# A cross-attention and mixture-of-experts kernel: the order of its front rearranged on every engine, with extra multiplications by ones on TensorE

## What was changed

Every engine's program for the front is put in a new order. VectorE does the scores of batch b+1 ahead of `attend(b)`, `move_v(1)` and `pack(0)` change places, and the splits of the last two experts' w1 go behind `pack(1)`. GpSimd does the first norms of batches 0 to 2 first, and three of its six w1 splits after the scatters of batch 0. ScalarE's w1 roundings move behind the copies of the attention path, `move_keys` is cut in two, and the last two moves change places. TensorE does `fold_query(1)`, `score(1)` and `score(2)` earlier; the scores get banks 5, 4, 0 and 5, and since bank 0 is the back loop's, TensorE waits for batch 2's ranks and sums ahead of that loop. In the load queue, rows and columns of batches 1 and 2 go ahead of w1's first two parts. `stir(n)` multiplies a matrix of ones by ones n times with 512 columns each, into a bank that is written anew later: 5 times at the beginning, 3 before `fold_query(0)`, 3 before `score(0)`. The ones are set on VectorE instead of GpSimd.

```diff
         def sc_of(b):
-            return bank[4 + b % 2]
+            return bank[(5, 4, 0, 5)[b]]
...
             sp.dma_start(vb[:, 0:D], bv_row.to_broadcast([KEYS, D])).then_inc(s_bv, 16)
-            load_w1(0)
             load_rows(1)
             load_cols(1)
-            load_w1(1)
+            load_w1(0)
             load_rows(2)
             load_cols(2)
+            load_w1(1)
             load_w1(2)
-            load_w1(3)
             fill(0)
...
             load_cols(3)
+            load_w1(3)
             sp.dma_start(w2[:], w2_cols).then_inc(s_w2, 16)
...
             nc.gpsimd.memset(under[:], float(P)).then_inc(s_under0, 1)
-            nc.gpsimd.memset(ones_b[:], 1.0).then_inc(s_onesb, 1)
             nc.gpsimd.memset(pick[:], 0.0).then_inc(s_pad, 1)
...
             first_norm(0)
+            first_norm(1)
+            first_norm(2)
             split_w1(0)
             split_w1(1)
-            first_norm(1)
+            second_norm(0)
             split_w1(2)
-            split_w1(3)
-            first_norm(2)
-            second_norm(0)
-            first_norm(3)
-            split_w1(4)
             scatter(0, 0)
             second_norm(1)
+            first_norm(3)
             scatter(0, 1)
+            split_w1(3)
+            split_w1(4)
+            second_norm(2)
             split_w1(5)
-            second_norm(2)
             scatter(1, 0)
...
-            def move_keys(i):
+            def move_m(i):
                 a, z = KEY_PARTS[i]
...
                                      ACT.Copy).then_inc(s_m, 1)
+
+            def move_cb(i):
+                a, z = KEY_PARTS[i]
                 act.wait_ge(s_cb_ps, i + 1)
...
             move_k(0)
-            move_keys(0)
-            round_w1(0)
-            round_w1(1)
+            move_m(0)
+            move_cb(0)
             move_k(1)
...
             softmax_exp(0)
-            round_w1(2)
-            round_w1(3)
+            move_m(1)
             move_eT(0)
-            move_keys(1)
-            round_w1(4)
-            round_w1(5)
-            normalise(0)
+            move_cb(1)
+            round_w1(0)
+            round_w1(1)
             move_xw(1)
             softmax_exp(1)
+            round_w1(2)
             move_eT(1)
-            round_w1(6)
-            round_w1(7)
+            round_w1(3)
+            round_w1(4)
+            normalise(0)
+            round_w1(5)
             move_xw(2)
             softmax_exp(2)
+            round_w1(6)
             move_eT(2)
+            round_w1(7)
             normalise(1)
...
             softmax_exp(3)
+            move_eT(3)
             normalise(2)
-            move_eT(3)
...
         def _(dve):
+            nc.vector.memset(ones_b[:], 1.0).then_inc(s_onesb, 1)
             nc.vector.memset(ones[:], 1.0).then_inc(s_ones, 1)
...
                 last.then_inc(s_score, 1)
+
+            def score_max(b):
                 dve.wait_ge(s_score, b + 1)
...
             rep_bv()
+            first_stats(1)
             scores(0)
+            score_max(0)
             move_u()
-            first_stats(1)
+            first_stats(2)
             move_v(0)
+            scores(1)
+            score_max(1)
             attend(0)
...
             select(0)
-            first_stats(2)
+            move_v(1)
             keep_ranks(0)
+            norm_bias(0)
             pack(0)
-            norm_bias(0)
-            scores(1)
-            move_v(1)
-            first_stats(3)
+            scores(2)
+            score_max(2)
             attend(1)
...
             select(1)
-            scores(2)
+            first_stats(3)
             keep_ranks(1)
             tile_table(0)
-            for e in range(W1_POOL, E):
-                split_w1(e)
             norm_bias(1)
...
             scores(3)
+            score_max(3)
             keep_ranks(2)
...
             norm_bias(2)
+            for e in range(W1_POOL, E):
+                split_w1(e)
...
                     pe.wait_ge(s_m, i)
-                    pe.wait_ge(s_cb, i)
                 nc.tensor.matmul(m_ps[:, a:z], wq_c[:], kT[:, a:z], start=True, stop=True).then_inc(s_m_ps, 1)
                 pe.wait_ge(s_bqrep, 1)
+                if i >= 1:
+                    pe.wait_ge(s_cb, i)
                 nc.tensor.matmul(cb_ps[:, a:z], bq_rep[:], kT[:, a:z], start=True, stop=True).then_inc(s_cb_ps, 1)
...
                 pe.wait_ge(s_wr, 1)
-                if b >= 2:
-                    pe.wait_ge(s_seen, b - 1)
-                    pe.wait_ge(s_x2, J * (b - 1))
+                if b == 2:
+                    pe.wait_ge(s_k, 2)
+                if b == 3:
+                    pe.wait_ge(s_seen, 1)
+                    pe.wait_ge(s_x2, J)
                 for j in range(J):
...
                 last.then_inc(s_sc_ps, 1)
+
+            def stir(n):
+
+                for _ in range(n):
+                    nc.tensor.matmul(av_ps[:].rearrange("p (j d) -> p j d", d=P), ones_b[:],
+                                     ones_b[:].unsqueeze(1).to_broadcast([P, J, P]), start=True, stop=True)
...
+            pe.wait_ge(s_onesb, 1)
+            stir(5)
             pe.wait_ge(s_fpack, 16)
...
             centre_router()
+            stir(3)
             pe.wait_ge(s_wqc, 1)
             fold_query(0)
+            stir(3)
             score(0)
...
             route_values()
+            fold_query(1)
             project_values(0)
...
             transpose_attn(0)
+            score(1)
             weigh_values(0)
-            fold_query(1)
-            score(1)
+            score(2)
             project_values(1)
-            count(0)
             transpose_attn(1)
             weigh_values(1)
-            score(2)
-            count(1)
+            count(0)
             transpose_attn(2)
             score(3)
+            count(1)
             weigh_values(2)
...
             load_experts(0)
+            pe.wait_ge(s_seen, 3)
+            pe.wait_ge(s_x2, 3 * J)
             pe.wait_ge(s_w1lo_p, W1_POOL)
```

## The computation

```python
x = x + attn(layernorm(x), ctx, ctx, Wq, bq, Wk, bk, Wv, bv)      # softmax(q k^T) v
h = layernorm(x)
probs = softmax(h @ router_w.T)                                   # 8 experts
topk_w, sel = top_k(probs, 2)
combine = (one_hot(sel, 8) * topk_w[..., None]).sum(axis=1)
u = einsum('td,eid->tei', h, w1)                                  # 512 outputs: 256 gate, 256 value
y = u[..., 256:] * silu(u[..., :256])
x = x + einsum('tei,ehi,te->th', y, w2, combine)
```

## Where the time went without the edit

| | |
|---|---|
| median of 3 runs | 173.45 us (173.01 to 173.5) |
| the profiled execution | 171.88 us, span 170.2 us |
| PE (TensorE) matmuls | 113.9 us busy, 67% of the span |
| DVE (VectorE) | 93.6 us, 55% |
| POOL (GpSimd) | 87.5 us, 51% |
| ACT (ScalarE) | 68.6 us, 40% |

### One profiled run, no edit

One profiled execution on the slowest core, in us unless ns is written; L12 is line 12 of the kernel. 1 busy time (PEld: TensorE's weight loads), 2 busy tenths in 40 slices (PEclk: granted clock), 3 DMA queues, 4 the chain that ended last, 5 costly groups with the idle time before them and its releaser, 6 DMA issues.

```text
span 170.2 us, 2980 instructions
## 1 busy us (share of the span) xinstructions
PE 113.9 (67%) x676; PEld 94.5 (56%) x676; DVE 93.6 (55%) x385; ACT 68.6 (40%) x170; POOL 87.5 (51%) x105
## 2 busy tenths in 40 slices
PE   2597806565229580999998999999998899820000
PEld 2586705464218360788767868868777678710000
DVE  3571963884933942386575566544459475365013
ACT  4172436052365216445456455455456456300000
POOL 8578055788457778776000774000001777757730
PEclk9999975555556999699999999999999999995555
DMA  3899994001411111334332355222332334355411
GB/s 75 290 366 427 377 425 205 31 33 62 125 48 62 46 50 42 112 108 125 110 93 79 92 139 139 67 78 70 88 99 74 108 110 127 91 175 108 108 46 62
DMA packets 21464, 21.57 MB, mean 127 GB/s; under 512 B 2299, under 2 KB 18376, under 8 KB 21192
## 3 DMA queue, kind: packets, MB, share of 16 engines
q1 hardware_dynamic: 19400, 17.18, 31.1%
q0 software_dynamic: 2048, 4.20, 8.9%
HBM read 11.28 MB, written 10.09 MB: 126 GB/s over the span
## 4 chain that ended last, share of the span: by engine, by line
PE 43%; issue 14%; DMA 13%; DVE 10%; POOL 9%; ACT 4%; SPq 3%; POOLq 1%; DVEq 0%; ACTq 0%
PE bank L982 12%; DMA xt<-x_sorted 7%; PE bank L973 5%; PE bank L961 5%; POOL x_sorted L401 5%; PE bank L962 5%; PE bank L964 5%; PE bank L949 4%; DMA w_raw<-w_cols 4%; PE bank L927 4%; POOL w_raw L411 2%; DVE x L631 2%; ACT xn L488 1%; DMA w_raw<-y_sorted,slots 1%; DVE st L654 1%
## 5 line engine op out<-in xcount | busy, mean ns | idle before, releaser
L411 POOL DMA_INDIRECT w_raw<-y_sorted,slots x32 | 32.6, 1018 | 50.9 <-DMA y_sorted<-ob 42.1
L401 POOL DMA_INDIRECT x_sorted<-xn,slots x32 | 32.2, 1006 | 12.9 <-issue 12.9
L787 DVE TENSOR_TENSOR y<-bank,sg 128x256 f32<-128x256 f32 x53 | 21.9, 423 | 22.7 <-ACT sg L510 21.9
L510 ACT ACTIVATE sg<-bank 128x256 f32<-128x256 f32 x53 | 20.2, 383 | 34.8 <-PE bank L964 34.8
L982 PE MATMUL bank<-w,yT 128*128 x212 | 28.4, 276 | 1.2 <-DVE ob L795 0.7
L961 PE MATMUL bank<-w,xhT 128*128 x53 | 24.2, 457 | 6.2 <-ACT xhT L503 6.2
L982 PEld LDWEIGHTS bank<-w,yT 128*128 128x128 f32 x212 | 25.9, 192 | 1.6 <-issue 1.6
L964 PE MATMUL bank<-w,xlT 128*128 x53 | 21.9, 413 | 0.0
L962 PE MATMUL bank<-w,xhT 128*128 x53 | 21.9, 413 | 0.0
L795 DVE COPY ob<-bank 128x256 f32<-128x256 f32 (+1 forms) x28 | 11.5, 410 | 12.4 <-PE bank L982 11.8
L517 ACT ACTIVATE yT<-bank 128x512 f32<-128x512 f32 (+1 forms) x28 | 16.1, 574 | 3.8 <-PE bank L973 2.3
(11 more groups left out here) (115 smaller groups left out, 151.4 us busy)
## 6 DMA issues: line engine op xcount, KB each, us to landing
xt<-x_sorted SPq DMA_DIRECT2D x25, 128.0 KB
y_sorted<-ob SPq DMA_DIRECT2D x25, 128.0 KB, 1.9
w_raw<-w_cols SPq DMA_DIRECT2D x4, 512.0 KB, 7.3
x_sorted<-zeros SPq DMA_DIRECT2D x2, 960.0 KB, 13.7
x_sorted<-zeros SPq DMA_DIRECT2D x1, 1472.0 KB, 16.3
x<-x_rows SPq DMA_DIRECT2D x4, 256.0 KB, 6.7
xT<-x_cols SPq DMA_DIRECT2D x4, 256.0 KB, 6.8
w<-w_cols SPq DMA_DIRECT2D x1, 1024.0 KB, 13.3
```

Of the source, the lines that this page charges most:

```text
L401: nc.gpsimd.indirect_dma_start(out=x_sorted[g], out_offset=bass.IndirectOffsetOnAxis(ap=slots[:, b, i:i + 1], axis=0), in_=xn2[:, b * J + ...
L411: nc.gpsimd.indirect_dma_start(out=ga[:, b, i, :], out_offset=None, in_=y_sorted[g], in_offset=bass.IndirectOffsetOnAxis(ap=slots[:, b, i: ...
L510: nc.scalar.activation(sg[:, k % NSG, :], h_ps[k % 2][:, 0:F], ACT.Silu).then_inc(s_sg, 1)
L787: nc.vector.tensor_tensor(y[:, k % NY, :], h_ps[k % 2][:, F:2 * F], sg[:, k % NSG, :], ALU.mult).then_inc(s_y, 1)
```

## Timing with the edit

The edit saved 2.8% of the run time.

The changed kernel takes 168.41 us (median of 10 runs, 166.92 to 170.38) against 172.97 us for the kernel before in as many runs (171.35 to 173.5). The ratio is 0.9717, with a 95% interval of 0.9667 to 0.9767: faster by 2.8%. The ratio compares the fast runs of both kernels; three of the changed kernel's ten runs, from 169.88 us up, are slow ones. The forecast was 167.0 us, between 164.5 and 169.6. The profiled execution of the changed kernel took 169.28 us (span 167.6), which lies in the upper half of its runs; against the profiled execution of before (171.88) it gains only 2.6 us.

What follows compares the result with a forecast made beforehand. GpSimd's arrival at batch 1's first scatter was taken as the bound: first scatter at 23.3 plus 18.2 us of queue gives 41.5, 6.8 us earlier. With 6.5 us off in all, 173.45 - 6.5 = 167.0 us, between 164.5 and 169.6.

Steps and rivals of the forecast that it cites:

- the prediction's first step: TensorE's back loop: from 67.67 us it runs almost without a gap, so the end moves with the dense part's beginning.
- The prediction's sum: GpSimd between batch 0's and batch 1's first scatters: eight scatters 10.2, three norms 4.2, three splits 3.8, in all 18.2 us.
- a clause on VectorE: Batch 2's ranks and sums should be ready by then, since VectorE no longer waits a whole softmax per batch.
- VectorE's new order for batch 2's ranks and sums: With these ready by the time batch 1's scatters begin, TensorE's loop starts some 7 us earlier too.
- the way to a slower time: VectorE and ScalarE wait in turn for loads and GpSimd's norms; batch 0's places at about 30, 174.2 us; slower: chance 0.05.
- The term that was mis-sized: Front: batch 0's places at about 23 us, first scatter at 23.3, batch 1's scatters at 41.5 instead of 48.26.
- under a microsecond a batch on a path that GpSimd bounds: Stirring may double the clock of parts of the front, saving this much; it could cost some tenths at the beginning.

## Looking back

### Why the prediction was right, and where it was off

**The main cause.** The kernel became faster (ratio 0.9717) because GpSimd begins batch 1's scatters earlier, at 44.44 us instead of 48.26 in the profiles. Behind them stand twelve scatters, a norm and ScalarE's normalisation of batch 3, and only then does TensorE go into the dense part of the back loop, at 64.16 instead of 67.67. Over eight profiled kernels (before, changed, and six variants), in which batch 1's first scatter lay between 41.02 and 54.15, the dense part began 19.4 to 20.3 us after it each time and the span ended 121.5 to 125.1 us after it. That the end goes with this moment was the prediction's first step, and it held, to within these 3.6 us for the end.

**What held the moment back.** The prediction named GpSimd. In the kernel before that was not the last wait: GpSimd was through with its earlier work at 44.49 and then idle for 3.76 us, until VectorE had computed batch 1's places (the rows of the sorted array where its tokens go) at 47.42. The scatter began 0.84 us behind them, as it did, 0.84 and 0.85 us behind, in the two variants that kept only one half of the change (GpSimd's old order in the changed kernel, GpSimd's new order in the kernel before). With the new orders VectorE has these places 5.15 us earlier, at 42.27, while GpSimd comes to this point at 44.26, hardly earlier than before, and its queue is now the bound. So what the profiles show as the gain is the wait for VectorE, which fell away. The prediction's sum had no term for batch 1's places; that they came in time was hoped for in a clause on VectorE and not worked out.

**GpSimd's queue as the bound.** The prediction counted eight scatters, three norms and three w1 splits, 18.2 us, between batch 0's first scatter and batch 1's, with GpSimd hardly waiting. Measured: 18.3 us. With two of the six w1 splits moved to VectorE the distance was 15.88 us and the kernel took 165.33 us, so in the changed kernel the queue is the bound there. The margin is small: with four splits batch 1's places were ready 0.95 us ahead of the scatter, and it needs 0.84.

**The joint order.** The prediction relied on VectorE's new order for batch 2's ranks and sums, and they were in time. TensorE's loop began 3.9 us earlier (50.87 to 46.97) and not 7; its last wait, 6.41 us, was for VectorE's splits of the last two experts' w1, which now stand behind the places of batches 1 and 2. That wait did not move the dense part, ahead of which TensorE waited another 4.20 us. The runs show that the two orders belong together: the changed kernel with GpSimd's old order took 178.72 us, the kernel before with GpSimd's new order alone 177.94, against 173.37 for the kernel before on that chip. In each, a norm stands on GpSimd behind work that another engine's order delivers late, and VectorE waits for that norm: 5.73 us for batch 1's first norm in the one, 3.58 us for batch 0's second norm in the other. This is the danger that the prediction named as the way to a slower time, queues waiting in turn for each other; in the full change GpSimd's and VectorE's orders fit, and it did not come.

**The term that was mis-sized.** The prediction put batch 0's places at 23 us and its first scatter at 23.3, a gain of 6.8 us at batch 1's first scatter and 6.5 in all. In the profile the places came at 25.05 and the first scatter at 26.14, so the gain was 3.82 us there, and 3.51 at the dense part. Two parts make up the 2.8 us by which the first scatter came late. The smaller is the step from places to scatter, 1.1 us instead of 0.3; it was 1.1 us in all five profiles of kernels with the new orders, counting those with an item or two moved. The scatter also needs ScalarE's normalisation of batch 0, which the prediction left out: in these five it ended 0.08 to 0.15 us behind the places, and the scatter began 1.0 us behind it. The larger part is TensorE's clock: after a warm start TensorE sat idle for 2.43 us until 12.59, the granted clock fell to half (0.50 from 15 to 19 us), and the scores of batch 1 took 1.91 us, as in the kernel before, where they take 1.02 at full clock. From 12.59 to the places it took 12.46 us; without any stirring the same stretch took 10.76 us and the places came at 22.9, and with the idle stretch filled by eight more multiplications it took 10.37 and they came at 23.12: about the 23 that was forecast.

**The stirring.** The prediction gave it under a microsecond a batch on a path that GpSimd bounds. It brought nothing that can be measured: without it the ratio was 0.9724 (0.9637 to 0.981). In the profiled execution its effect on batch 0's path was even a loss of 2 us, since it brought TensorE sooner to the wait behind which the clock was at half. The prediction had no such loss.

**What stays open.** Between the dense part's start and the end the changed kernel's profile loses 0.9 us of its 3.51 (the spans differ by 2.6). The medians differ by 4.6 us and the ratio stands for 4.9, more than that one profile shows. The changed kernel's ten runs spread over 3.5 us: the five up to 168.08 us had a mean granted clock of 0.838 to 0.849, the five from 168.73 us up one of 0.802 to 0.837. What divides them was not tried. The fall on batch 0's path is not peculiar to one execution: all four profiles of kernels with the stirring and an unfilled wait show it. Nor does a gain of 2 us at batch 1's first scatter in one profile show safely in the time: of the three variants that had it, batch 1's stats done later (ratio 0.955) is clear of the changed kernel, while no stirring (0.9724) and the filled wait (0.9657) are not. The new orders of VectorE, ScalarE, TensorE and the loads were never put back one by one, so their shares are unknown.

### What to carry to other kernels

Find the moment behind which everything is fixed (here GpSimd's first scatter of batch 1, with the dense part 19.4 to 20.3 us after it) and count the queue that leads to it operation by operation; that sum was right to 0.1 us, while the time of the queue's first item, guessed from other engines' chains, was off by 2.8. Then ask which engine is ready last at that moment: an idle time of 3.76 us ahead of that scatter in GpSimd's row said here that it was another one. An order of several in-order queues is one design: GpSimd's new order alone cost 2%, and all the others without it 3%. Multiplications meant to keep TensorE's clock up brought nothing here, since a wait of 2.43 us followed them before the matmuls that count.

### What the runs showed of the hardware

**A VectorE operation held by GpSimd.** In the changed kernel's timeline an addition of 128 x 32 numbers with both inputs in SBUF, 0.19 us elsewhere, took 2.79 us while GpSimd did two w1 splits:

```profile
38.97 2.79 DVE L705 TENSOR_TENSOR slot_e<-seen,base 128x32 f32<-128x32 f32 x1
39.21 2.49 POOL L390 TENSOR_TENSOR w<-w_raw,w 128x512 fp32r<-128x512 f32 x2
```

It ended at 41.76, as the splits did (41.70); with one split in that place instead of two the same addition took 1.57 us. The Trainium skill, in SBUF — State Buffer, section Who interferes with whom, says that a VectorE instruction with two SBUF inputs contends with a GpSimd instruction that reads SBUF, and that the port pair that they share is an exclusive lock. The trace agrees, in that the addition was held to the splits' end; by the records it began 0.24 us ahead of them, and the runs do not show what held it in that time. Here it cost nothing, since batch 1's places were still ready 2.17 us ahead of GpSimd. On batch 0's path it did cost: in three variants (no stirring, the filled wait, batch 1's stats later) an operation on 128 x 4 numbers ahead of the places took 1.01 us beside a w1 split instead of 0.15.

**The column of the granted clock at the start.** In the kernel before the column shows 1.00 up to 21 us, yet batch 0's scores, at 7.12, took 2.01 us, as long as later ones at 0.50 (1.90); after the stirring they took 1.02. So up to its first change the column does not tell here which clock the matmuls ran at; their durations do. Without the stirring, too, it is the 1.02 us of batch 1's scores that shows the full clock, and not the 1.00 beside them.
